# First experts of a two-layer graph and expert network: statistics of the front norm two steps sooner, skip, bank and value projection moved

### Which function is being tuned?

```python
x = x + gnn0(layernorm(x), adj)          # attention, 2048 nodes, width 128
x = x + ffn0(layernorm(x))               # the "first experts": 8 experts, top 2
x = x + gnn1(layernorm(x), adj)          # Wh = h @ W, scores from Wh @ a, masked softmax
x = x + ffn1(layernorm(x))               # second experts

def ffn0(tokens):
    probs = softmax(tokens @ router_w.T)
    rw, re = top_k(probs, 2)
    combine = zeros(N, E); combine[arange(N)[:, None], re] = rw / rw.sum(-1)
    out = tokens                         # the skip: the normed tokens themselves
    for e in range(8):
        h = gelu(tokens @ w1[e] + b1[e])
        out = out + combine[:, e:e+1] * (h @ w2[e] + b2[e])
    return out
```

### What was edited?

Five things move, all in the first experts. The front norm's statistics for group `g + 2` are taken at step 6 of group `g`, where they were taken at step 0 of group `g + 1`. GpSimd adds the skip of group `g + 1` after the other norm's centring and the gate's power. The front norm, gates and gate rows of group 1 use PSUM bank 3, where all groups from 1 on used bank 7; its transposes wait for the copied gate rows of group 0, and no longer for the last exponentials of the attention. The value projection (`wh`) comes behind the mix of its step on TensorE, and behind the gelu on ScalarE.

```diff
-        PRE_AT = {"stats": 0, "turn": 2, "hi": 2, "lo": 2, "gates": 3, "rows": 7}
+        PRE_AT = {"stats": 6, "turn": 2, "hi": 2, "lo": 2, "gates": 3, "rows": 7}
...
+        def pre_bank(g):
+            return FIRST_BANK if g == 1 else PRE_BANK
...
         def experts_pe(pe, g):
             for e in range(EXPERTS + 1):
                 if g < LAST and e == PRE_AT["turn"]:
-                    norm_turn(pe, pre, g + 1, PRE_BANK, (at[0].s["normed"], TILES))
+                    held(pe, (rows_copied, g + 1))
+                    norm_turn(pe, pre, g + 1, pre_bank(g + 1),
+                              *(((at[0].s["normed"], TILES),) if pre_bank(g + 1) == PRE_BANK else ()))
                 if g < LAST and e == PRE_AT["gates"]:
-                    gates_pe(pe, 0, g + 1, g + 1, PRE_BANK)
+                    gates_pe(pe, 0, g + 1, g + 1, pre_bank(g + 1))
                 if g < LAST and e == PRE_AT["rows"]:
-                    terms_turn_pe(pe, g + 1, PRE_BANK)
+                    terms_turn_pe(pe, g + 1, pre_bank(g + 1))
...
                 if e < EXPERTS:
                     mix_pe(pe, g, e)
+                if g > 0 and e == post_at(g)["wh"]:
+                    wh_pe(pe, g - 1)
                 if e == OUT_AT and g > 0:
                     moe_turn_pe(pe, g - 1)
...
         # post_pe
-            if e == when["wh"]:
-                wh_pe(pe, j)
...
         # experts_act: norm_hi and rows_act take pre_bank(g + 1); then, behind fire_act
+                if g > 0 and e == post_at(g)["wh"]:
+                    wh_act(act, g - 1)
...
         # post_act
-            if e == when["wh"]:
-                wh_act(act, j)
...
         # experts_dve: norm_lo and gate_dve take pre_bank(g + 1)
-                    if e == PRE_AT["stats"] and g > 0:
-                        norm_stats(dve, pre, g + 1, g + 1, (at[0].s["x_done"], PAIR * (g + 2)))
...
+                if g + 2 <= LAST and e == PRE_AT["stats"]:
+                    norm_stats(dve, pre, g + 2, g + 2, (at[0].s["x_done"], PAIR * (g + 3)))
                 if g > 0:
                     post_dve(dve, g - 1, e, post_at(g))
...
             # gpsimd, for each g
                 if 0 < g < LAST:
                     norm_neg_gp(gp, pre, g + 1, g + 1)
                     norm_rstd(gp, pre, g + 1)
                     norm_centre_gp(gp, pre, g + 1, g + 1, g + 1)
-                    skip_gp(gp, g + 1, g + 1)
                 if g > 0:
                     norm_neg_gp(gp, post, GROUPS + g - 1, g - 1)
                     norm_rstd(gp, post, GROUPS + g - 1)
                     norm_centre_gp(gp, post, GROUPS + g - 1, g - 1, g - 1)
                 if g < LAST:
                     gate_exp_gp(gp, g + 1)
+                if 0 < g < LAST:
+                    skip_gp(gp, g + 1, g + 1)
```

More of the change, by code:

```diff
@@ L1170, in experts_act @@
                 if g < LAST and e == PRE_AT["hi"]:
-                    norm_hi(act, pre, g + 1, g + 1, PRE_BANK)
+                    norm_hi(act, pre, g + 1, g + 1, pre_bank(g + 1))
                 if g < LAST and e == PRE_AT["rows"]:
-                    rows_act(act, g + 1, PRE_BANK)
+                    rows_act(act, g + 1, pre_bank(g + 1))
                 if g > 0 and e == OUT_AT:
@@ L1227, in experts_dve @@
                 if g < LAST:
-                    if e == PRE_AT["stats"] and g > 0:
-                        norm_stats(dve, pre, g + 1, g + 1, (at[0].s["x_done"], PAIR * (g + 2)))
                     if e == PRE_AT["lo"]:
-                        norm_lo(dve, pre, g + 1, g + 1, PRE_BANK)
+                        norm_lo(dve, pre, g + 1, g + 1, pre_bank(g + 1))
                     for k in steps_at.get(e, ()):
-                        gate_dve(dve, 0, g + 1, g + 1, PRE_BANK, k)
+                        gate_dve(dve, 0, g + 1, g + 1, pre_bank(g + 1), k)
                     if e == 6:
```

### What does the profiler show before the change?

The page is one execution under the profiler, slowest core; times in us unless marked ns, Lnnn a source line. Parts: engine busy times, 40 slices in busy tenths (PEclk is TensorE's granted clock), DMA queues, the critical chain, the costliest instruction groups (busy, mean ns, idle before and its releaser), DMA issues. The chain is left out here.

```text
span 263.5 us, 4794 instructions; the slowest of 8 cores (261.7 to 263.5 us)
## 1 busy us (share of the span) xinstructions
PE 231.8 (88%) x1544; PEld 158.0 (60%) x1544; DVE 195.3 (74%) x614; ACT 154.8 (59%) x267; POOL 124.5 (47%) x168
## 2 busy tenths in 40 slices
PE   1689889999999998999989979779989978993995
PEld 0545547777777766777767534334545433982795
DVE  1949999888989999998867268886576575666533
ACT  1354776667676785757677755626536437761341
POOL 2799999766566898562011501681480060301100
PEclk9999999999999999999999999999999999999599
DMA  6984777474445414940000000000000000000000
GB/s 166 253 249 160 223 208 189 131 238 162 160 159 159 162 40 154 288 160 1 2 0 2 1 0 0 2 0 0 1 4 0 1 0 2 1 2 0 0 2 20
DMA packets 6798, 21.78 MB, mean 83 GB/s; under 512 B 1491, under 2 KB 4214, under 8 KB 4470
## 3 DMA queue, kind: packets, MB, share of 16 engines
q1 hardware_dynamic: 6624, 21.28, 26.4%
q10 hardware_dynamic: 150, 0.20, 0.4%
HBM read 21.35 MB, written 0.13 MB: 81 GB/s over the span
## 5 line engine op out<-in xcount | busy, mean ns | idle before, releaser
L449 POOL TENSOR_SCALAR mask_slot<-slotA 128x256 bf16<-128x256 int32 x56 | 65.3, 1166 | 22.2 <-DVE mx L497 19.1
L538 ACT ACTIVATE pT<-bank 128x512 f16<-128x512 f32 x64 | 38.0, 598 | 30.2 <-PE bank L520 30.0
L560 PE MATMUL bank<-pT,v 128*128 128x256 f16 x384 | 51.4, 273 | 0.0
L533 DVE TENSOR_TENSOR pT<-bank,pT 128x512 f16<-128x512 f32 x64 | 42.9, 685 | 9.0 <-ACT pT L538 8.1
L474 PE MATMUL bank<-xT,tT 128*128 128x512 f16 x192 | 45.7, 387 | 0.0
L520 PE MATMUL bank<-ident,z 128*128 128x128 f32 x256 | 38.4, 274 | 4.5 <-DVE pT L533 3.6
L560 PEld LDWEIGHTS bank<-pT,v 128*128 128x128 f16 x384 | 37.5, 98 | 3.8
L520 PEld LDWEIGHTS bank<-ident,z 128*128 128x128 f32 x256 | 29.7, 141 | 10.4 <-issue 5.6
L497 DVE CUSTOM_DVE_ANT_0 z<-bank,mask_slot 128x512 f32<-128x512 f32 x56 | 35.2, 683 | 0.6
L831 PE MATMUL bank<-hid_ring,w2a 128*128 128x512 f32 x64 | 33.4, 602 | 1.6 <-DVE hid_ring L820 1.4
L509 ACT ACTIVATE z<-z,neg_max 128x2048 f32<-128x2048 f32 x16 | 31.9, 1996 | 1.8 <-DVE neg_max L501 1.8
(11 more groups left out here) (217 smaller groups left out, 370.2 us busy)
## 6 DMA issues: line engine op xcount, KB each, us to landing
slotA<-in_adj SPq DMA_DIRECT2D x16, 1024.0 KB, 6.3
x<-in_x SPq DMA_DIRECT2D x4, 256.0 KB, 5.6
w1b_raw<-in_w1b SPq DMA_DIRECT2D x1, 1024.0 KB, 10.5
w2b<-in_w2b SPq DMA_DIRECT2D x1, 1024.0 KB, 13.8
raw<-in_w1a SPq DMA_DIRECT2D x1, 512.0 KB, 8.2
w2a<-in_w2a SPq DMA_DIRECT2D x1, 512.0 KB, 7.3
raw<-in_wqkv ACTq DMA_DIRECT2D x1, 192.0 KB, 4.7
out<-x SPq DMA_DIRECT2D x1, 128.0 KB, 1.9
```

The costliest lines, as they stand in the source:

```text
L449: return eng.tensor_scalar(mask_of(n)[:, cols], adj_slot[:, n % ADJ_RING, cols], 0.0, MASKED, ALU.is_le, ALU.mult)
L533: eng.tensor_tensor(pT16[:, u // 2, keys, 1, rows], src, pT16[:, u // 2, keys, 0, rows], ALU.subtract).then_inc(A.s[f"spilled{q % 2}"], 1)
L538: eng.activation(pT16[:, u // 2, keys, 0, rows], src, ACT.Copy).then_inc(A.s["spilled_hi"], 1)
L560: mm = pe.matmul(bank[6 + w][:, 0:PAIR * P], v16[:, j, s, :], pT16[:, w, j, t, :], start=j == 0 and n == 0, stop=j == TILES - 1 and n == 2)
```

### How fast was the old version?

| | before |
|---|---|
| median of 3 runs | 265.58 us (265.21 to 265.70) |
| the profiled execution's own time | 265.42 us |
| its span, slowest of 8 cores | 263.5 us (261.7 to 263.5) |
| TensorE busy over the span | 231.8 us (88%) |
| VectorE busy | 195.3 us (74%) |
| ScalarE busy | 154.8 us (59%) |
| GpSimd busy | 124.5 us (47%) |

### Did it help?

New time over old: 1.0173, so slower.

The changed kernel takes 270.26 us where the kernel before takes 265.64 us beside it: 1.0173 times as long, 95% interval 1.0153 to 1.0193. It is slower by 4.6 us, where 2.5 us less was forecast. The profiled execution took 269.87 us, its span is 267.9 us, and the other cores lie within 0.9 us of it. (Some executions, one of the changed kernel's four among them, were disturbed by a lower clock on some cores; only undisturbed ones are compared, and rows come from an undisturbed core.)

The account below looks back on a forecast made before the run. TensorE was taken to work almost without a break in the first experts, pausing only before the norms' transposes. Gains 1.4 + 0.5 + 0.6 + 0.6 = 3.1 us, less 0.3 and 0.3, net 2.5: 263.1 us, range 261.9 to 264.4.

Parts of the forecast that it names:

- TensorE's waits of 1.9 us for the front norm: First experts, two waits before the front norm's transposes: statistics two steps sooner put its chain ahead, so 1.9 us go.
- 1.1 us at the other PSUM bank: Group 1's transposes, behind ScalarE's late exponentials: they begin 1.1 us sooner; 0.6 us counted, as the copy behind follows ScalarE.
- The other norm's chain starts 1.4 us sooner: GpSimd, either group: with centring and skip out of its way, the chain starts when its statistics are ready, 1.4 us sooner.
- its waits of 2.3 us: TensorE's two waits for the other norm's centred tiles, 2.3 us together, each ending with GpSimd's serial chain.
- 2.0 had been counted up to there: Group 1, gains counted: 1.4 us for both norms' waits and 0.6 us for the other bank.
- the sum: First experts: gains 1.4 + 0.5 + 0.6 + 0.6 = 3.1 us, charges 0.3 and 0.3, net 2.5 us.
- The statistics in front of a weighing: Group 0, VectorE called the busier engine: statistics and aggregation, 0.86 and 0.38 us, precede an expert's weighing; charged 0.3 us.
- The value projection, moved behind the mix: Without it between them, the spread may wait for copied gate rows, 0.1 to 0.2 us in two groups; charged 0.3.
- The strongest way to a slower kernel: VectorE saturated: both 1.24 us blocks delay weighing, spread waits, other norm's chain ends unchanged; near 266.4 us; 0.08 slower by over 0.2%.

### Why was the prediction wrong?

The main cause: GpSimd's skip (adding the normed tokens back), put behind the gate's power, runs at the very moment when VectorE adds 1.0 to that power's result. The addition took 1.15 us instead of 0.17, in two of the four groups, and ended with the skip to within 0.03 us. The rest of the other norm (the one behind the experts) stands close behind it in VectorE's program, so TensorE paused 2.24 us and then ran 3.5 us at 1.2 GHz. Letting the addition write to PSUM, and the reciprocal behind it read there, with nothing else changed, brought the kernel from 270.3 to 266.4 us; putting the skip back alone, to 266.65 us. The second cause is the value projection in its new place, 2.4 us by itself.

This is what the Trainium skill, "SBUF — State Buffer", section "Who interferes with whom", describes: VectorE and GpSimd share a pair of SBUF ports as an exclusive lock, and a `tensor_scalar` in a two-port mode that comes second waits for GpSimd's whole instruction. "VectorE: DVE Perf Modes", section "Why PSUM operands drop a tier", in the same skill adds that an operand in PSUM rules such a mode out. The traces agree: 1.15 us to SBUF and 0.17 us to PSUM beside the same 1.26 us skip. That it is this lock, no trace shows by itself.

The parts of the prediction, one by one.

*TensorE's waits of 1.9 us for the front norm (the one ahead of the experts) go, by the statistics taken sooner, and 1.1 us at the other PSUM bank.* Right. No transpose of the front norm waited after the change; group 1's began 1.7 us sooner, group 2's 2.6 us sooner, or 1.25 and 2.15 without the 0.45 us by which the profiled execution was ahead already when the first experts began.

*The other norm's chain starts 1.4 us sooner with the skip out of its way, and its waits of 2.3 us go.* The waits went, and its transposes in group 1 came 3.1 us sooner without that 0.45, where 2.0 had been counted up to there: the chain began 2.0 us sooner, and its centring took 1.74 us in place of 2.84, which the sum did not have. The failing step is here: the skip was taken out of one place and put at nothing in the other, where it cost 3.9 us. It was to be asked what VectorE does in those 1.26 us. Besides, the skip did not have to move: with the skip put back and the statistics left sooner, the chain ahead of it ended early and 2.5 us of idle time followed it.

*What TensorE finds behind those transposes was not asked.* The rest of the other norm is VectorE's, behind twelve gate steps, and the last two of them stand behind a wait for GpSimd's power. Even with the skip and the value projection put back, TensorE waited 1.2 us there and 2.5 us in all for weighings, where the kernel before had waited 1.0 us for VectorE in the same stretch. So the rest of the change gave 1.95 us (263.76 against 265.71, ratio 0.9912, interval 0.9897 to 0.9928), where the sum without its 0.3 us for the value projection stands at 2.8 us. That part of the sum was right in kind and some 0.85 us too large.

*The statistics in front of a weighing cost 0.3 us, as VectorE is the busier engine in group 0.* The charge was no shortfall: TensorE's waits for weighings in group 0 grew from 1.0 to 1.1 us. The reading was wrong, though: from 148 to 168 us TensorE was busy for 17.95 us and VectorE for 14.43.

*The value projection, moved behind the mix (the experts' second product), costs 0.1 to 0.2 us in two groups, for the spread of the gate.* Looked at in the wrong group. Moved alone it cost nothing there: from the front norm's transposes for group 2 to the other norm's in the last group 43.78 us passed on core 0, where 44.06 had. In the last one ScalarE's copy of it is the last instruction ahead of the table load and the exponentials of the second attention; behind the mix it waited 1.67 us where it had waited 0.55, the pause of TensorE grew from 1.0 to 2.1 us, and half clock followed. Moved alone, with the kernel otherwise as before, it made 267.88 us of 265.52: 2.4 us, where 0.3 us had been charged.

*Clock.* The sum had no term for it. A wait was priced at its length: but at 179.1 and at 227.0 us a pause of 2.24 and of 2.12 us was followed by 3.5 and 3.4 us at half clock, by estimate another 1.7 us each. A pause of 1.67 us in the kernel before had left the clock at 1.00. The Trainium skill, "TensorE: Matmul & The Clock Gate", section "What's actually happening", has the half rate as the default state and activity as what releases it; the granted clock of 0.51 and 0.50 behind the two pauses agrees.

The sum, with measured terms: 1.95 us gained by statistics and bank, some 3.9 us lost by the skip's new place (two stalls, each 1.0 us longer for it, and 1.75 us of half clock account for 3.7), some 2.4 us by the value projection; net 4.4 us slower, against 4.6 measured. The strongest way to a slower kernel had been told as VectorE too full for its weighings, 266.4 us; VectorE's lateness was the right place, but the mechanism and the size were not.

### What carries over to other kernels?

When an operation moves on GpSimd, price it where it lands: look at what VectorE runs beside it (here a small addition from SBUF to SBUF; other forms were not tested), and at what stands behind that in VectorE's program. When an engine's last instruction ahead of a new stage moves back, that stage starts later, even if the group it came from gains. And price a growing pause of TensorE by its length plus the half clock that may follow, on the slowest core.

### What did the runs show of the hardware?

- VectorE's addition over 128x4 numbers took 1.15 to 1.16 us beside a 1.26 us GpSimd addition, and 0.17 us beside the same one when its result went to PSUM.
- The same pause of TensorE did not always cost the clock. Behind 2.12 us ahead of the second attention half clock followed on all eight cores of the changed kernel, on five with the value projection moved alone, and on one with the addition writing to PSUM; why it differed, no run shows. The pauses of 1.67 us and less in the first experts left the clock at 1.00.
- GpSimd's centring of one 128x128 tile took 0.44 us as a rule and up to 1.52 us in the kernel before, in a stretch in which VectorE ran one instruction of 1.22 us.
